# A constant in the squares' 33rd column, the tokens' parts turned twice, and five chunks of the next projection ahead of experts 2 and 3

## The diff under test

Four things are done. First, the squares get a 33rd column that holds 32 x eps; it is set once, and the sum over 33 columns then has eps in it. The factor 1/32 goes into ScalarE's square root and into the Newton step, and VectorE's operation that applied both on 25 values per partition is gone. Second, `Z16` holds the two parts once instead of twice, so one of ScalarE's two copies and VectorE's copy of the low part are gone. Third, the second half of the partitions in PSUM is now written by a second turn of the same 64 columns: 50 turns per image instead of 25, each with 64 output rows instead of 128. Fourth, from the second step on, five chunks of the next image's projection are issued ahead of experts 2 and 3 and not behind them. The first three are made also for the first image, whose tokens are worked on at the end of the attention stage.

```diff
-def newton_rsqrt(link, eng, r, v, t):
+def newton_rsqrt(link, eng, r, v, t, scale=1.0):
-    link(eng.scalar_tensor_tensor(out=t, in0=t, scalar=-0.5, in1=v, op0=ALU.mult, op1=ALU.mult))
+    link(eng.scalar_tensor_tensor(out=t, in0=t, scalar=-0.5 * scale, in1=v, op0=ALU.mult, op1=ALU.mult))
...
-                 sb("T1", [P, 4, NC, C]), sb("XH", [P, NC, C]), sb("SQ", [P, NC, C]), sb("Z16", [P, NC, G, C], F16),
+                 sb("T1", [P, 4, NC, C]), sb("XH", [P, NC, C]), sb("SQ", [P, NC, C + 1]), sb("Z16", [P, NC, 2, C], F16),
...
+                nc.gpsimd.memset(fin.SQ[:, :, C:C + 1], C * LN_EPS)
...
@@ finish, tensor
-                    last = nc.tensor.transpose(psK[:, s % 2, q * P:(q + 1) * P],
-                                               Z16[:, k].rearrange("p s c -> p (s c)"), ident16[:])
+                    for r in range(2):
+                        last = nc.tensor.transpose(psK[P // 2 * r:P // 2 * r + P // 2, s % 2, q * P:(q + 1) * P],
+                                                   Z16[:, k].rearrange("p s c -> p (s c)"), ident16[:])
...
-                weighed((2, 3))
-                ahead(range(0, 8))
+                if n == 1:
+                    weighed((2, 3))
+                    ahead(range(0, 8))
+                else:
+                    ahead(range(0, 5))
+                    weighed((2, 3))
+                    ahead(range(5, 8))
                 weighed((4,))
...
@@ finish, scalar
-                    nc.scalar.activation(SQ[:], XH[:], ACT.Square).then_inc(t1_sq, 1)
+                    nc.scalar.activation(SQ[:, :, 0:C], XH[:], ACT.Square).then_inc(t1_sq, 1)
                     act.wait_ge(t1_var, n + 1)
-                    nc.scalar.activation(lrs[:], lvar[:], ACT.Sqrt).then_inc(t1_std, 1)
+                    nc.scalar.activation(lrs[:], lvar[:], ACT.Sqrt, scale=1.0 / C).then_inc(t1_std, 1)
...
-                        for s in (0, 2):
-                            nc.scalar.activation(Z16[:, :, s, :], XH[:], ACT.Copy).then_inc(z_high, 1)
+                        nc.scalar.activation(Z16[:, :, 0, :], XH[:], ACT.Copy).then_inc(z_high, 1)
...
@@ finish, vector
-                    link(nc.vector.tensor_reduce(lvar[:], SQ[:], AX.X, ALU.add))
-                    nc.vector.tensor_scalar(lvar[:], lvar[:], 1.0 / C, LN_EPS, ALU.mult, ALU.add).then_inc(t1_var, 1)
+                    nc.vector.tensor_reduce(lvar[:], SQ[:], AX.X, ALU.add).then_inc(t1_var, 1)
...
-                    dve.wait_ge(z_high, n * 2 + 1)
-                    mark(nc.vector.tensor_tensor(Z16[:, :, 1, :], XH[:], Z16[:, :, 0, :], ALU.subtract))
-                    settled()
-                    nc.vector.tensor_copy(Z16[:, :, 3, :], Z16[:, :, 1, :]).then_inc(z16_ready, 1)
+                    dve.wait_ge(z_high, n + 1)
+                    nc.vector.tensor_tensor(Z16[:, :, 1, :], XH[:], Z16[:, :, 0, :], ALU.subtract).then_inc(z16_ready, 1)
```

More of the change, by code:

```diff
@@ L1320, in _ @@
                         act.wait_ge(fin.t1_cen, 1)
-                        nc.scalar.activation(fin.SQ[:], fin.XH[:], ACT.Square).then_inc(fin.t1_sq, 1)
+                        nc.scalar.activation(fin.SQ[:, :, 0:C], fin.XH[:], ACT.Square).then_inc(fin.t1_sq, 1)
             act.wait_ge(fin.t1_var, 1)
-            nc.scalar.activation(fin.lrs[:], fin.lvar[:], ACT.Sqrt).then_inc(fin.t1_std, 1)
+            nc.scalar.activation(fin.lrs[:], fin.lvar[:], ACT.Sqrt, scale=1.0 / C).then_inc(fin.t1_std, 1)
             keep(N - 1, NT - 1)
             act.wait_ge(fin.xh_ready, 1)
-            for s in (0, 2):
-                nc.scalar.activation(fin.Z16[:, :, s, :], fin.XH[:], ACT.Copy).then_inc(fin.z_high, 1)
+            nc.scalar.activation(fin.Z16[:, :, 0, :], fin.XH[:], ACT.Copy).then_inc(fin.z_high, 1)
         @block.gpsimd
@@ L1442, in first_tokens @@
                 dve.wait_ge(fin.t1_sq, 1)
-                link(nc.vector.tensor_reduce(fin.lvar[:], fin.SQ[:], AX.X, ALU.add))
-                nc.vector.tensor_scalar(fin.lvar[:], fin.lvar[:], 1.0 / C, LN_EPS, ALU.mult, ALU.add).then_inc(fin.t1_var, 1)
+                nc.vector.tensor_reduce(fin.lvar[:], fin.SQ[:], AX.X, ALU.add).then_inc(fin.t1_var, 1)
                 dve.wait_ge(fin.t1_std, 1)
                 link(nc.vector.reciprocal(fin.lrs[:], fin.lrs[:]))
-                newton_rsqrt(link, nc.vector, fin.lrs[:], fin.lvar[:], fin.ltmp[:])
+                newton_rsqrt(link, nc.vector, fin.lrs[:], fin.lvar[:], fin.ltmp[:], 1.0 / C)
                 link(nc.vector.tensor_tensor(fin.XH[:], fin.XH[:], per_token(fin.lrs[:]), ALU.mult))
@@ L1451, in first_tokens @@
                 dve.wait_ge(fin.z_high, 1)
-                link(nc.vector.tensor_tensor(fin.Z16[:, :, 1, :], fin.XH[:], fin.Z16[:, :, 0, :], ALU.subtract))
-                nc.vector.tensor_copy(fin.Z16[:, :, 3, :], fin.Z16[:, :, 1, :]).then_inc(fin.z16_ready, 1)
+                nc.vector.tensor_tensor(fin.Z16[:, :, 1, :], fin.XH[:], fin.Z16[:, :, 0, :],
+                                        ALU.subtract).then_inc(fin.z16_ready, 1)
             nc.vector.memset(V[HALF:P, :, NF], 0.0)
@@ L1633, in step @@
                     pe.wait_ge(z16_ready, 1)
-                    pe.wait_ge(z_high, 2)
+                    pe.wait_ge(z_high, 1)
                     turn_tokens(0, range(NC))
@@ L1649, in step @@
                     pe.wait_ge(z16_ready, n + 1)
-                    pe.wait_ge(z_high, n * 2 + 2)
+                    pe.wait_ge(z_high, n + 1)
                     turn_tokens(n, range(0, 8))
@@ L1809, in step @@
                     dve.wait_ge(t1_sq, n + 1)
-                    link(nc.vector.tensor_reduce(lvar[:], SQ[:], AX.X, ALU.add))
-                    nc.vector.tensor_scalar(lvar[:], lvar[:], 1.0 / C, LN_EPS, ALU.mult, ALU.add).then_inc(t1_var, 1)
+                    nc.vector.tensor_reduce(lvar[:], SQ[:], AX.X, ALU.add).then_inc(t1_var, 1)
                     dve.wait_ge(t1_std, n + 1)
                     link(nc.vector.reciprocal(lrs[:], lrs[:]))
-                    newton_rsqrt(link, nc.vector, lrs[:], lvar[:], ltmp[:])
+                    newton_rsqrt(link, nc.vector, lrs[:], lvar[:], ltmp[:], 1.0 / C)
                     link(nc.vector.tensor_tensor(XH[:], XH[:], per_token(lrs[:]), ALU.mult))
```

## The program it belongs to

```python
def _layernorm(x, axis=-1, eps=1e-05): ...        # (x - mean) / sqrt(var + eps)

router_probs = softmax(x @ router_w + router_b)    # x: the normalised tokens, 8 experts
top_p, top_i = top_k(router_probs, 2)
top_p = top_p / sum(top_p)
expert_out = einsum('bnd,edc->bnec', x, expert_w) + expert_b
gathered = take_along_axis(expert_out, top_i)
t = t + einsum('bnk,bnkc->bnc', top_p, gathered)   # then back to channels x points
```

## The kernel as it stood

| | |
|---|---|
| median of 3 runs | 2670.52 us (2670.18 to 2671.5) |
| the profiled execution, its own time | 2670.73 us |
| its span | 2668.6 us |
| TensorE (PE) busy over the span | 2402.8 us, 90% |
| VectorE (DVE) busy | 2313.6 us, 87% |
| ScalarE (ACT) busy | 1593.7 us, 60% |
| GpSimd (POOL) busy | 407.9 us, 15% |
| in the last stage, 2400 to 2500 us: PE, DVE, ACT, POOL busy | 88.2, 92.2, 38.4, 62.0 us of 100 |
| granted TensorE clock there | 0.74 of full speed |

### One profiled run, no edit

How to read it: one execution, slowest core, us unless ns; L and a number is a source line. 1 busy time by engine, 2 the same in 40 slices (tenths; PEclk the granted TensorE clock), 3 DMA queues, 4 the chain that set the end, 5 groups by cost and what they waited for, 6 DMA issues and landing times. The chain is left out here.

```text
span 2668.6 us, 46972 instructions
## 1 busy us (share of the span) xinstructions
PE 2402.8 (90%) x18454; PEld 974.8 (37%) x18454; DVE 2313.6 (87%) x4140; ACT 1593.7 (60%) x2090; POOL 407.9 (15%) x456
## 2 busy tenths in 40 slices
PE   3889888379999999999999999999999998898887
PEld 1344343112222222222222222222222223787875
DVE  5486875699999999999999999999999993899997
ACT  1153343337777777777777777777777777243333
POOL 0021121300000001000000000000000000566666
PEclk9999999579999999999999999999999999677777
DMA  7797793510202212202012022021020001233230
GB/s 170 172 272 206 211 272 101 168 43 1 61 1 61 61 68 61 54 9 61 19 43 62 1 61 61 1 61 39 24 61 1 25 25 52 70 110 104 80 110 25
DMA packets 68110, 206.29 MB, mean 77 GB/s; under 512 B 20630, under 2 KB 33554, under 8 KB 61234
## 3 DMA queue, kind: packets, MB, share of 16 engines
q1 hardware_dynamic: 64034, 185.27, 25.2%
q0 software_dynamic: 3040, 15.57, 1.6%
q10 hardware_dynamic: 816, 2.46, 0.3%
HBM read 80.14 MB, written 61.31 MB: 53 GB/s over the span
## 5 line engine op out<-in xcount | busy, mean ns | idle before, releaser
L1395 DVE TENSOR_REDUCE at_XM<-at_psX 128x1 f32<-128x448 f32 x2688 | 1546.1, 619 | 88.7 <-PE at_psX L1220 68.0
L1301 ACT ACTIVATE at_PR<-at_psS 128x896 f32<-128x896 f32 x1344 | 1163.4, 915 | 455.8 <-PE at_psS L1196 453.9
L1238 PE MATMUL at_psV<-at_PR,at_V 128*32 128x448 f32 x5376 | 645.2, 552 | 0.1
L1196 PE MATMUL at_psS<-at_US,at_KS 128*128 128x448 f16 x2688 | 636.3, 356 | 1.0 <-ACT at_PR L1301 0.7
L1220 PE MATMUL at_psX<-at_KS,at_US 64*128 64x448 f16 x1344 | 489.7, 364 | 65.2 <-DVE at_XM L1395 43.0
L1220 PE MATMUL at_psX<-at_KS,at_UH 64*128 64x448 f16 x1344 | 489.7, 364 | 0.0
L1220 PEld LDWEIGHTS at_psX<-at_KS,at_US 64*128 64x128 f16 x1344 | 124.6, 93 | 719.7 <-DVE at_XM L1395 660.2
L1196 PEld LDWEIGHTS at_psS<-at_US,at_KS 128*128 128x128 f16 x2688 | 201.6, 98 | 272.0 <-ACT at_PR L1301 114.1
L1358 POOL CAST at_mrow<-at_mt 7x128 f16<-7x128 f32 x64 | 17.9, 279 | 1609.9 <-DVE at_mt L1414 1257.0
L1713 POOL TENSOR_TENSOR fi_WE<-fi_WE 128x256 f32<-128x256 f32 (+1 forms) x224 | 214.4, 983 | 99.6 <-DVE fi_WE L1767 99.4
L414 PE MATMUL psA<-sb_stacks,sb_lhs 128*32 128x448 f32 x1568 | 158.4, 550 | 6.2 <-DVE sb_X L882 6.2
(11 more groups left out here) (217 smaller groups left out, 1997.0 us busy)
## 6 DMA issues: line engine op xcount, KB each, us to landing
sums<-at_O SPq DMA_DIRECT2D x16, 1568.0 KB, 6.3
fi_SUMS<-sums SPq DMA_DIRECT2D x16, 1568.0 KB, 6.8
sb_stacks<-sb_T SPq DMA_DIRECT2D x64, 270.5 KB, 6.9
sb_stacks<-sb_Xp SPq DMA_DIRECT2D x64, 248.8 KB, 6.9
sb_stacks<-sb_Xp SPq DMA_DIRECT2D x64, 248.0 KB, 6.0
sb_stacks<-sb_T SPq DMA_DIRECT2D x64, 172.5 KB, 7.8
at_KS<-key_stacks SPq DMA_DIRECT2D x32, 208.0 KB, 6.8
fi_RES<-residual SPq DMA_DIRECT2D x16, 400.0 KB, 7.3
```

The costliest lines, as they stand in the source:

```text
L1196: last = nc.tensor.matmul(psS[:, at % 2, k, 0:TILE], KS[:, b, (2 * c + k) * P:(2 * c + k + 1) * P], US[:, b, t * TILE:(t + 1) * TILE], sta ...
L1238: last = nc.tensor.matmul(psV[C * q:C * q + C, 0:TILE], V[:, b, G * k + q, :], PR[:, (n * 2 * STEPS + 2 * q4 + q // 2) % PRS, q % 2, :], s ...
L1301: nc.scalar.activation(PR[:, f % PRS], psS[:, at % 2, :, 0:TILE], ACT.Exp).then_inc(p_ready, 1)
L1395: nc.vector.tensor_reduce(o, psX[:, (at + j) % 3, 0:TILE], AX.X, ALU.max).then_inc(x_done, 1)
```

## Forecast, written ahead of the run

VectorE's and TensorE's nearly equal paths to the turns bound each last-stage step: 1.4 us gained less 0.4 us leaves 1.0 us in 15 steps, plus about 1 us for the first image: 2670.5 - 16 = 2654.5 us, range 2640 to 2667.

## Measured

The kernel needs nearly the same time, 0.19% less.

The changed kernel took 2666.45 us (median of 22 executions, 2656.32 to 2675.92) against 2671.36 us of the kernel before in the same sessions (22 executions, 2667.15 to 2676.95). The ratio is 0.9981 with an interval of 0.9973 to 0.9990: faster by 0.19%, 5 us, where 16 us were forecast. The executions of the changed kernel lie up to 20 us apart, those of the kernel before 10 us. The profiled one was its fastest: 2656.32 us, a span of 2654.2 us. So its trace shows the changed kernel at its best, not at its median.

The account below looks back on a forecast made before the run.

Parts of the forecast that it names:

- The five chunks fit into the gap ahead of experts 2, without holding them up: TensorE, last stage: five projection chunks take 1.2 us and fit the 1.59 us gap, without delaying experts 2.
- Both paths lose 1.4 us: Last stage, up to the turns: VectorE's path loses 1.4 us of operations and hand-overs, TensorE's about as much by moved chunks.
- Pairs overlap, charge 0.4 us: TensorE's turns, last stage: the two half-width turns of a pair overlap, so 25 more turns cost 0.4 us per step.
- The rival that was named: TensorE's paired turns do not overlap: 3.2 us more per step, kernel 15 us slower, 2685 us; chance of slower 0.11.

## Afterwards

### Why the prediction was wrong

**The main cause.** Of the 16 us forecast the kernel gained 5, in a second set of runs 2. Some 7 us are missing because TensorE's path did not get shorter by as much as VectorE's; 4 to 7 us more are lost to the five chunks moved ahead. The change is worth 9.2 us as long as the five chunks stay behind experts 2 and 3: with them put back there the kernel took 2661.9 us, against 2671.2 us before. With the whole change it gained only 4.9 us in one set of runs and 2.2 us in another, the latter on the same chip (2669.0 us). So the five chunks take 4 to 7 of the 9 us back. They stand between the sums of the image before (TensorE's matmuls on line L1614, which add up the folded experts' outputs and the tokens) and experts 2. Where TensorE's clock is low during the sums, these end up to 1.9 us behind the gates, the chunks add 1.1 us, and experts 2, the third weighed unit and the layernorm all start late. In an execution of 2670.6 us seven of 14 steps were so, 8.0 us of delay in sum; one of 2662.5 us had no such step. With two chunks ahead instead of five the kernel took 2664.3 us, 6.2 us under the kernel before.

**"The five chunks fit into the gap ahead of experts 2, without holding them up": the step that failed.** The gap of 1.59 us was read from one step of the kernel before, at the full clock. In that kernel the sums end 0.6 to 1.0 us before the gates in every step from the second on. In the step that was read (timeline, the end of the sums and of the gates):

```profile
2451.33 0.38 PE L1614 MATMUL fi_psB<-fi_ident,fi_T 128*32 128x128 f32 x2
...
2452.15 0.37 DVE L1855 TENSOR_TENSOR fi_WT<-fi_SEL,fi_g 128x200 f32<-128x200 f32 x1
```

There the chunks alone were harmless, 2670.1 against 2671.2 us. But the gap belonged to a step with the low clock over the projection. The rest of the change moved the low clock: with the chunks put back, eight of 14 steps had sums that ended 0.8 to 1.0 us *behind* the gates. In all nine traces it goes with the clock, from the second step on: with 2.4 GHz through the last 5 us of the sums they ended 0.6 to 1.0 us before the gates, with 1.2 GHz for part of that time 0.3 to 1.9 us behind them. Four of their matmuls took 1.06 us at the low clock and 0.61 us at the high one.

**"Both paths lose 1.4 us": right for VectorE, wrong for TensorE, the second step that failed.** VectorE's path from the fourth unit to the ready tokens went from 8.1 to 6.8 us. TensorE's path was summed from its own work, but experts 5 and 6 stand in it, and experts 5 cannot start before VectorE has weighed the fourth unit. That was so in the kernel before (timeline; the first of the two weighings ends at 2457.14 us):

```profile
2456.47 1.28 DVE L1767 TENSOR_TENSOR fi_WE<-fi_psE,fi_WT 128x512 f32<-128x512 f32 x2
...
2457.80 1.04 PE L1599 MATMUL fi_psE<-fi_wz,fi_ZS 128*128 128x256 f16 x4
```

So only some 0.6 of the 1.2 us moved could be gained there, and in five other steps nothing, as TensorE already waited. In the changed kernel it sat at that wait for 1.29 us, and the 13 chunks behind it took 5.59 us at the low clock as before. TensorE's end of experts 7 and 8, counted from the gates, went from 12.7 us on average to 12.1 us, and the tokens' from 12.7 to 11.4 us. So the first turn came 0.63 us after the tokens were ready. In the two faster traces steps without a late layernorm took 23.9 us, against 24.5 us before: 1.3 us gained by VectorE, less 0.5 us of waiting for TensorE, less 0.2 us from the turns to the gates. That is 0.65 us a step and 9 us in all, where 1.0 us a step and 16 us in all were forecast; the late steps take the rest.

**"Pairs overlap, charge 0.4 us": the overlap was right, the charge too small where the clock is low.** Sixteen turns took 1.06 us against 1.03 us for eight. What was not counted is the change between forms. In a step at the low clock, the changed kernel's turns (128*64) and experts (128*128) follow each other like this (timeline):

```profile
2621.73 1.06 PE L1578 MATMUL fi_psK<-fi_ident,fi_Z 128*64 128x128 f16 x16 [0.98 <-DVE fi_Z L1824]
2622.72 0.61 PE L1599 MATMUL fi_psE<-fi_wz,fi_ZS 128*128 128x256 f16 x2
2623.26 0.64 PE L1578 MATMUL fi_psK<-fi_ident,fi_Z 128*64 128x128 f16 x8
2623.83 0.61 PE L1599 MATMUL fi_psE<-fi_wz,fi_ZS 128*128 128x256 f16 x2
2624.37 1.49 PE L1578 MATMUL fi_psK<-fi_ident,fi_Z 128*64 128x128 f16 x24
```

and the kernel before, also at the low clock, where both have one form:

```profile
2466.14 0.63 PE L1599 MATMUL fi_psE<-fi_wz,fi_ZS 128*128 128x256 f16 x2
2466.56 0.63 PE L1578 MATMUL fi_psK<-fi_ident,fi_Z 128*128 128x128 f16 x4
2466.99 0.64 PE L1599 MATMUL fi_psE<-fi_wz,fi_ZS 128*128 128x256 f16 x2
2467.42 1.49 PE L1578 MATMUL fi_psK<-fi_ident,fi_Z 128*128 128x128 f16 x12
```

From the first turn (2465.31 there) to the third group of turns it was 2.11 us before and is 2.64 us now: four changes of form, 0.53 us in sum, an estimate of 0.13 us each. From the first turn to the gates' first operation such steps take 6.23 us, against at most 5.55 us in the kernel before. The Trainium skill, TensorEngine Tiling (Array Packing), section Key Properties, says that a change of the tiling mode, not just of the tile, drains TensorE. The trace fits that, with 0.13 us for each change.

With the parts stored twice and turned once again, and the chunks left ahead, the kernel took 2663.3 us, 5.7 us less than with the whole change on the same chip. In that run's trace the sums ended before the gates in all steps from the second on. So the loss takes both parts: the turns made twice bring the sums into reach of the five chunks, as far as one trace of each kernel shows. With either part undone the kernel is 8 to 9 us under the kernel before. A cost of the doubled turns by themselves is not shown: the kernel with the chunks put back has them, and it took 2661.9 us.

**The rival that was named**, turns that do not overlap and a kernel 15 us slower, did not happen. The missing gain lay with the chunks moved ahead, which had been called free and counted as shortening TensorE's path in full.

**What stays open.** Each step has the clock low for part of it, and where that part lies differs from one execution to the next: of 34 executions of the whole change, the nine at a mean clock of 0.936 or more took 2662 us, the 13 at 0.932 or less 2671 us. Why one execution goes one way and the next the other was not settled. Part of the spread lies elsewhere: of the 6.4 us between the two faster traces of the changed kernel 5.2 us lie ahead of the first gates. The constant column was not run alone, so its share of the gain is not measured. Nor was it settled why kernels with VectorE's shorter path and no late layernorm all come to steps of 23.9 us on average: with three more chunks moved, the wait ahead of the first turn went from 0.63 to 0.05 us, and the time from the turns to the gates rose from 5.5 to 6.2 us, so the one gain was lost in the other place, while the late layernorms lengthened these steps further.

### What to carry to other kernels

Work moved into a gap ahead of a wait is free only as long as what stands before the gap ends in time, so look at the latest step and the lowest clock, not at a typical one. Where two engines hand work to each other within a path, shortening the one engine's own work only brings it to its next wait. Here TensorE's clock went down once per step, and shortening one engine's path moved the low part onto other work. So measure the parts of a change together and one by one: here each of two parts was harmless without the other, and together they took back 4 to 7 of 9 us. Read more than one trace when executions spread: the first two, both at the fast end, had one late layernorm between them, the third had seven.

### What the runs showed of the hardware

TensorE was busy all through the 13 chunks (32-bit, 33 columns moved for each 128 x 128 weights), and the granted clock still stayed at 0.50: 5.59 us for 26 matmuls, 0.43 us for a chunk against 0.24 us at 2.4 GHz. The Trainium skill, TensorE: Matmul & The Clock Gate, section The HAM clock gate, has the same two levels, 1.2 and 2.4 GHz, and has the clock follow how busy TensorE has been recently. In these traces the two levels agree. Over the 13 chunks the second is not seen: the records have no idle time in these 5.59 us, and the clock did not rise in them.

Two 128*64 tiles with the same 64 columns of weights overlap fully: 16 turns took 1.06 us where 8 full ones took 1.03 us, both at the low clock. Changing between that form and the full one cost some 0.13 us each time at the low clock, an estimate from four changes.
